# Three DRAM planes with adding scatters in place of five planes with plain ones

## The chip, the cores and the metric

The kernel runs on one core of one Trainium2 chip. The metric is the device time of one execution in microseconds (us), the slowest core's, which here is the only one. The engines are named as in the profile: PE is TensorE (PEld its weight loads), DVE is VectorE, ACT is ScalarE, POOL is GpSimd, SP is SyncE. A trailing q (SPq, ACTq) is the engine's sequencer, which issues DMAs.

## The reference

Two layers, each a residual sum `x + ffn(cond(x))`, over 1,024 tokens of width 128. The change lies in the second one's feed-forward part:

```python
S = jax.nn.sigmoid(xt @ Wg).T                 # 8 experts x 1024 tokens
G, I = jax.lax.top_k(S, k)                    # each expert picks its k = 256 tokens
ex = xt[I]
hid = jax.nn.gelu(jnp.einsum('ekh,ehf->ekf', ex, W1) + b1[:, None, :], approximate=False)
out = (jnp.einsum('ekf,efh->ekh', hid, W2) + b2[:, None, :]) * G[..., None]
new_x = jnp.zeros_like(xt).at[I.reshape(-1)].add(out.reshape(-1, h))
```

Each expert picks 256 different tokens, and one token may be picked by several experts, so the last line adds rows that meet. Within one expert no token appears twice.

## The kernel before

Layer two has eight experts. Expert 7 is computed densely, over all 1,024 tokens, in four units of 256 rows ahead of the others. Experts 0 to 6 are sparse: GpSimd gathers an expert's 256 rows with two indirect DMAs of 128 rows (L480), TensorE transposes them (L801), multiplies them by W1 (L713), ACT applies gelu (L1054), and TensorE multiplies by W2 (L838 in two halves of the contraction; L820 for expert 6, and for the dense units). VectorE then scales the rows and adds the bias: `gated_bias` (L1394) prepares gate times bias, and `score` (L1402) writes the finished rows into `y1`, a ring of four experts that lies in the memory of `x_sb`. The profile therefore calls these rows x_sb. `score(e, h)` writes half h (128 rows) of expert e.

The finished rows must be added at their tokens. Experts 0 to 4 go by DRAM: five planes of 1,024 x 128 floats (512 KB each) are zeroed in good time, GpSimd scatters each expert's rows into a plane of its own with two indirect DMAs (`add`, L487, rows of 512 bytes), SyncE reads the plane back in two halves of 256 KB (L377; the profile calls the destination w_sb), and VectorE adds each half to the running sum `acc` (`take_part`, L1420; 512 columns of 128 partitions at a time; c_tok in the profile). The last plane is added by `take_last` (L1467).

Experts 5 and 6 (four blocks of 128 rows, SPREADS = 4) do not go by DRAM. `thirds_of` and ACT split their rows into three bf16 parts (L1409 and L1412 on VectorE, L1111 and L1114 on ACT), and TensorE spreads them over the tokens with one-hot matrices into two PSUM banks (`spread_out`, L849, 96 matmuls). VectorE adds these banks by `finish` (L1473) in three pieces, each of which is then stored.

Each engine runs its own list in the order written. Around the change it is:

- GpSimd: all 14 gathers, then the scatters of experts 0, 1, 2, 3, 4. Each scatter waits for its half's `score` (semaphore y1_kept).
- SyncE: for each plane it waits until both scatters of that plane have landed (semaphore `added[e]`), then issues the two loads, plane after plane.
- VectorE: gated_bias(1), score(0), the dense sum, and so on, always gated_bias(e+1) ahead of score(e). `take_part(0)` stands behind score(3), `take_part(1)` behind score(4), both ahead of the gated_bias and score of the next expert. After score(6) and its thirds come take_part(2), take_part(3), take_last(0), finish(0), take_last(1), finish(1), finish(2).
- score(4), score(5) and score(6) reuse the y1 places of experts 0, 1 and 2, and wait for `added[0]`, `added[1]` and `added[2]`.
- TensorE: the second half of expert 6's last product waits for score(5, 0), whose PSUM bank it reuses (`pe.wait_ge(y1_kept, NH * (n - HEAD) + h - 2)` in `down_e`).

Of the kernel before, what the change touches and what calls it, by code (L numbers as in the profile page):

```python
# [40 lines left out]
NH = CAP // P  # L41
ROW = C + E
SPARSE = 7
SPREADS = 4
PLANES = 5
DENSE = E - SPARSE
# [68 lines left out]
def adaln_moe(nc, xT, x, first, second, rows, w1, w2, cond_w, gate_w, v1, c1, v2, consts, out):  # L115
    with ExitStack() as ctx:
# [226 lines left out]
        GATHERS_AHEAD = SPARSE  # L343
        SCATTERS = NH * SPARSE - SPREADS
        SUM_BANKS = (5, 3)
        OUT_PIECES = [(0, 4), (4, 6), (6, NC)]
# [28 lines left out]
        def _(sp):  # L375
# [48 lines left out]

            for e in range(PLANES):
                sp.wait_ge(added[e], 16 * min(NH, SCATTERS - NH * e))
                for g in range(2):
                    load(part[e][:, 512 * g:512 * g + 512], plane_of(e, g), part_in[e] if g == 0 else rest_in[e])
            for g, (c0, c1_) in enumerate(OUT_PIECES):
# [7 lines left out]
        def _(pool):  # L437
# [44 lines left out]

            def add(e):
                for h in range(min(NH, SCATTERS - NH * e)):
                    pool.wait_ge(y1_kept, NH * e + h + 1)
                    i = e * NH + h
                    pool.indirect_dma_start(out=plane[e], out_offset=rows_at(idx1, i), in_=y1[:, e % Y1_RING, h],  # L487
                                            in_offset=None).then_inc(added[e], 16)

            pool.wait_ge(warm_idx_ready, 1)  # L490
# [7 lines left out]
            pool.wait_ge(zeroed, 16 * PLANES)  # L498
            for e in range(PLANES):
                add(e)  # L500
                if e + GATHERS_AHEAD < SPARSE:
                    gather1(e + GATHERS_AHEAD)

# [615 lines left out]
        def _(v):  # L1119
# [328 lines left out]
            for e in range(SPARSE):  # L1448
                if e + 1 < SPARSE:
                    gated_bias(e + 1)  # L1450
                for h in range(NH):
                    score(e, h)
                if NH * e >= SCATTERS:
                    thirds_of(e)
                if e == 0:
                    take_dense(0, range(CHUNKS))
                if e == 2:
                    spread_rows()
                if e in (3, 4):
                    take_part(e - 3)  # L1460
            for e in range(2, PLANES - 1):
                take_part(e)

# [11 lines left out]

            take_last(0, part_in[PLANES - 1])
            finish(0)
            take_last(1, rest_in[PLANES - 1])
            finish(1)
# [48 lines left out]
```

## Time and profile before

| | |
|---|---|
| runs | 150.88, 151.21, 157.90 us; median 151.21 |
| profiled execution | 150.44 us |
| its span, first to last instruction | 148.6 us |
| granted TensorE clock, mean | 1.000 |
| busy: PE, PEld, DVE, ACT, POOL | 139.0, 123.0, 94.4, 84.4, 63.2 us |
| DMA packets, bytes | 12997, 26.16 MB |

The profiled execution takes 1.8 us more than its span, for what lies before the first and behind the last instruction. All stretches named below are us from the start of the span. The busy shares are sums over the whole program; the part that the change touches lies in the last 25 us. A scatter's row in the POOL list is the time in which GpSimd issues it; its data lands later.

### The profile page before, as it was taken

How to read it: one execution, taken by the hardware profiler on the slowest of the kernel's cores; microseconds unless marked ns; L12 is line 12 of the kernel's file. 1: busy time of each engine (PE TensorE's matmuls, PEld its weight loads, DVE VectorE, ACT ScalarE, POOL GpSimd, SP SyncE). 2: the span in 40 equal slices, each digit the busy share in tenths (PEclk: the TensorE clock that was granted, in tenths of full speed). 3: DMA queues.
4: the chain of work that ended last, by engine and by line, in shares of the span. 5: the costliest groups of instructions: out<-in, count | busy, mean ns of one | idle time of the engine just before them, and what ended most of it. 6: DMA issues, size and time to landing. Idle time of an engine off the chain costs nothing.

```text
span 148.6 us, 3688 instructions
## 1 busy us (share of the span) xinstructions
PE 139.0 (94%) x1148; PEld 123.0 (83%) x1148; DVE 94.4 (64%) x313; ACT 84.4 (57%) x257; POOL 63.2 (43%) x72
## 2 busy tenths in 40 slices
PE   7999887999999999999999999999998999999980
PEld 3567687999999999984789987778977999999970
DVE  5367965555566555535399876878242497666893
ACT  0677925877777666640168778986326255557500
POOL 5320086754457555553500000002577787777000
PEclk9999999999999999999999999999999999999999
DMA  4997811899999893111810980031022212347544
GB/s 151 332 422 288 238 45 53 291 328 381 401 392 381 297 325 131 35 40 35 234 51 2 386 318 7 0 150 22 19 58 57 59 41 58 126 166 268 171 141 141
DMA packets 12997, 26.16 MB, mean 176 GB/s; under 512 B 2098, under 2 KB 5554, under 8 KB 12594
## 3 DMA queue, kind: packets, MB, share of 16 engines
q1 hardware_dynamic: 10336, 21.53, 41.3%
q0 software_dynamic: 1792, 3.73, 8.2%
q10 hardware_dynamic: 850, 0.66, 1.3%
q8 instruction: 10, 0.16, 0.4%
q14 instruction: 9, 0.07, 0.1%
HBM read 19.98 MB, written 5.93 MB: 174 GB/s over the span
## 4 chain that ended last, share of the span: by engine, by line
PE 69%; DVE 15%; DMA 6%; ACT 3%; issue 3%; POOL 1%; ACTq 1%; DVEq 0%
PE bank L631 13%; PE bank L621 13%; PE bank L713 9%; PE bank L838 7%; PE bank L820 4%; PE bank L585 3%; DMA got<-picked 2%; PE bank L680 2%; PE bank L689 2%; DMA xg<-rows,idx 2%; PE bank L522 2%; PE bank L512 2%; DVE c_tok L1420 2%; PE bank L790 2%; DMA picked<-y,sidx 2%
## 5 line engine op out<-in xcount | busy, mean ns | idle before, releaser
L974 ACT ACTIVATE hT<-bank,w_now 128x128 f32<-128x128 f32 x88 | 25.2, 369 | 11.3 <-PE bank L621 11.3
L1054 ACT ACTIVATE h1T<-bank,c_sb 128x256 f32<-128x256 f32 x44 | 18.3, 472 | 13.9 <-PE bank L713 13.8
L631 PE MATMUL bank<-w_sb,hT 128*128 (+1 forms) x184 | 24.4, 276 | 0.3 <-ACT hT L974 0.3
L621 PE MATMUL bank<-xg,w_now 128*128 (+1 forms) x176 | 23.3, 276 | 0.9 <-ACT xg L958 0.9
L458 POOL DMA_INDIRECT xs<-rows,gidx x15 | 15.2, 1011 | 19.2 <-DVE gidx L1203 9.8
L631 PEld LDWEIGHTS bank<-w_sb,hT 128*128 128x128 f32 x184 | 22.4, 192 | 0.5 <-ACT hT L974 0.5
L621 PEld LDWEIGHTS bank<-xg,w_now 128*128 128x128 f32 x176 | 21.4, 192 | 1.1 <-issue 1.1
L463 POOL DMA_INDIRECT picked<-y,sidx x16 | 15.6, 973 | 10.1 <-DVE y L1250 8.6
L480 POOL DMA_INDIRECT xg<-rows,idx x14 | 14.8, 1056 | 7.1 <-DVE idx L1379 3.5
L713 PE MATMUL bank<-xgT,v_sb 128*128 128x256 f32 x56 | 14.2, 384 | 0.1
L1250 DVE SCALAR_TENSOR_TENSOR y<-bank,pairm,y 128x128 f32 (+1 forms) x23 | 8.1, 351 | 9.6 <-PE bank L631 9.6
L1242 DVE SCALAR_TENSOR_TENSOR y<-b_sb,pairm,y (+1 forms) x23 | 8.1, 352 | 8.6 <-issue 7.9
L492 POOL DMA_INDIRECT xg<-in_x,warm_idx x1 | 1.0, 993 | 27.0 <-DVE gteq L1350 27.0
L838 PEld LDWEIGHTS bank<-v_sb,h1T 128*128 128x128 f32 x96 | 11.6, 192 | 0.3
L487 POOL DMA_INDIRECT plane<-x_sb,idx x10 | 10.4, 1044 | 3.0 <-issue 2.4
L838 PE MATMUL bank<-v_sb,h1T 128*128 128x128 f32 x96 | 11.7, 275 | 0.0
L512 PE MATMUL bank<-ones 128*128 128x512 bf16 x41 | 10.6, 416 | 1.1 <-DVE ones L1136 1.1
L1224 DVE COPY w_now<-w_sb 128x516 f32 (+1 forms) x22 | 10.0, 454 | 2.3 <-issue 2.0
L713 PEld LDWEIGHTS bank<-xgT,v_sb 128*128 128x128 f32 x56 | 9.8, 192 | 1.0 <-ACT xgT L1045 0.2
L820 PE MATMUL bank<-v_sb,h1T 128*128 128x128 f32 x80 | 10.1, 278 | 0.0
L820 PEld LDWEIGHTS bank<-v_sb,h1T 128*128 128x128 f32 x80 | 9.5, 192 | 0.2
L713 PE MATMUL bank<-w_eff,v_sb 128*128 128x256 f32 x32 | 9.2, 395 | 0.0
(214 smaller groups left out, 250.1 us busy)
## 6 DMA issues: line engine op xcount, KB each, us to landing
v_sb<-in_v SPq DMA_DIRECT2D x16, 256.0 KB
cw_sb<-in_cond_w SPq DMA_DIRECT2D x8, 386.5 KB
plane<-y SPq DMA_DIRECT2D x5, 512.0 KB, 5.3
w_sb<-plane SPq DMA_DIRECT2D x10, 256.0 KB, 3.1
w_sb<-in_w SPq DMA_DIRECT2D x2, 1024.0 KB, 7.4
w_sb<-in_w SPq DMA_DIRECT2D x1, 1290.0 KB, 7.5
w_sb<-in_w SPq DMA_DIRECT2D x1, 774.0 KB, 5.3
rows<-row SPq DMA_DIRECT2D x1, 544.0 KB, 3.4
```

Source lines behind the costliest of these rows:

```text
L458: pool.indirect_dma_start(out=xs[:, b % RING], out_offset=None, in_=rows0, in_offset=rows_at(gidx, b)).then_inc(gathered[b % RING], 16)
L463: pool.indirect_dma_start(out=picked, out_offset=rows_at(sidx, b), in_=y0[:, b], in_offset=None).then_inc(scattered, 16)
L480: pool.indirect_dma_start(out=xg[:, i], out_offset=None, in_=rows1, in_offset=rows_at(idx1, i)).then_inc(gathered1[e], 16)
L487: pool.indirect_dma_start(out=plane[e], out_offset=rows_at(idx1, i), in_=y1[:, e % Y1_RING, h], in_offset=None).then_inc(added[e], 16)
L512: pe.matmul(out_bank[:], ones[:], ones[:].unsqueeze(1).to_broadcast([P, 4, P]), start=True, stop=True)
L621: mm = pe.matmul(bank[2 + j % 2][:, P * f:P * f + P], w1_of[:, P * f:P * f + P], xsT[:, bass.ds((j - e) * P, P)], start=True, stop=True)
L631: mm = pe.matmul(bank[6 + j % 2][:, 0:C], hT[:, j % 2, P * f:P * f + P], w2_sb[:, bass.ds(e * (NF * C) + f * C, C)], start=(f == 0), stop= ...
L713: mm = pe.matmul(bank[UP_BANKS[u % 4]][:, CAP * f:CAP * f + CAP], v1_sb[:, e, P * fc:P * fc + P], rows_in, start=True, stop=True)
L820: mm = pe.matmul(bank[y_bank(n, h)][:, C * h:C * h + C], h1T[:, n % 2, f, P * h:P * h + P], v2_sb[:, e, f], start=(f == 0), stop=(f == NF ...
L838: mm = pe.matmul(bank[y_bank(n, h)][:, C * h:C * h + C], h1T[:, n % 2, f, P * h:P * h + P], v2_sb[:, e, f], start=(f == 0), stop=(f == NF ...
L974: ins = act.activation(hT[:, j % 2, P * f:P * f + P], bank[2 + j % 2][:, P * f:P * f + P], ACT.Relu, bias=w1_of[:, F + f:F + f + 1])
L1054: act.activation(h1T[:, n % 2, fc], bank[UP_BANKS[(2 * n + h) % 4]][:, CAP * f:CAP * f + CAP], ACT.Gelu, bias=c1_sb[:, e * NF + fc:e * NF ...
```

## The change

Three planes in place of five. Experts 0 and 1 share plane 0, experts 2 and 3 plane 1, expert 4 has plane 2. Experts 0, 2 and 4 scatter as before (`put_rows`); experts 1 and 3 scatter with `compute_op=ALU.add`, so that the transfer adds their rows to what the plane holds (`add_rows`). Since an adding transfer must not meet the plain one of the same plane, `add_rows(e)` first waits for `added[e - 1]`. GpSimd issues the experts in the order 0, 2, 1, 3, 4. SyncE reads a plane when the last expert of it has landed (1, 3, 4). VectorE takes plane 0 behind score(4), plane 1 after the last thirds, and the two halves of plane 2 one behind the other ahead of the three finishes.

```diff
--- before.py
+++ after.py
@@ -42,7 +42,7 @@
 ROW = C + E
 SPARSE = 7
 SPREADS = 4
-PLANES = 5
+PLANES = 3
 DENSE = E - SPARSE
 
 NJ = P // E
@@ -342,6 +342,9 @@
         W1_EARLY, W2_EARLY = 5, 4
         GATHERS_AHEAD = SPARSE
         SCATTERS = NH * SPARSE - SPREADS
+        PLANE_OF = (0, 0, 1, 1, 2)
+        ADD_ORDER = (0, 2, 1, 3, 4)
+        PLANE_LAST = (1, 3, 4)
         SUM_BANKS = (5, 3)
         OUT_PIECES = [(0, 4), (4, 6), (6, NC)]
 
@@ -422,10 +425,10 @@
             sp.wait_ge(sc_ready, 2)
             load(rows1.rearrange("(p c) d -> p c d", p=P), row[:], rows1_written)
 
-            for e in range(PLANES):
-                sp.wait_ge(added[e], 16 * min(NH, SCATTERS - NH * e))
+            for n, e in enumerate(PLANE_LAST):
+                sp.wait_ge(added[e], 16 * NH)
                 for g in range(2):
-                    load(part[e][:, 512 * g:512 * g + 512], plane_of(e, g), part_in[e] if g == 0 else rest_in[e])
+                    load(part[n][:, 512 * g:512 * g + 512], plane_of(n, g), part_in[n] if g == 0 else rest_in[n])
             for g, (c0, c1_) in enumerate(OUT_PIECES):
                 if g != 1:
                     sp.wait_ge(out_ready, g + 1)
@@ -480,12 +483,20 @@
                     pool.indirect_dma_start(out=xg[:, i], out_offset=None, in_=rows1,
                                             in_offset=rows_at(idx1, i)).then_inc(gathered1[e], 16)
 
-            def add(e):
-                for h in range(min(NH, SCATTERS - NH * e)):
+            def put_rows(e):
+                for h in range(NH):
                     pool.wait_ge(y1_kept, NH * e + h + 1)
                     i = e * NH + h
-                    pool.indirect_dma_start(out=plane[e], out_offset=rows_at(idx1, i), in_=y1[:, e % Y1_RING, h],
+                    pool.indirect_dma_start(out=plane[PLANE_OF[e]], out_offset=rows_at(idx1, i), in_=y1[:, e % Y1_RING, h],
                                             in_offset=None).then_inc(added[e], 16)
+
+            def add_rows(e):
+                pool.wait_ge(added[e - 1], 16 * NH)
+                for h in range(NH):
+                    pool.wait_ge(y1_kept, NH * e + h + 1)
+                    i = e * NH + h
+                    pool.indirect_dma_start(out=plane[PLANE_OF[e]], out_offset=rows_at(idx1, i), in_=y1[:, e % Y1_RING, h],
+                                            in_offset=None, compute_op=ALU.add).then_inc(added[e], 16)
 
             pool.wait_ge(warm_idx_ready, 1)
             pool.wait_ge(gteq_ready, 1)
@@ -496,10 +507,11 @@
             for e in range(GATHERS_AHEAD):
                 gather1(e)
             pool.wait_ge(zeroed, 16 * PLANES)
-            for e in range(PLANES):
-                add(e)
-                if e + GATHERS_AHEAD < SPARSE:
-                    gather1(e + GATHERS_AHEAD)
+            for e in ADD_ORDER:
+                if PLANE_OF.index(PLANE_OF[e]) == e:
+                    put_rows(e)
+                else:
+                    add_rows(e)
 
 
         @block.tensor
@@ -1456,10 +1468,9 @@
                     take_dense(0, range(CHUNKS))
                 if e == 2:
                     spread_rows()
-                if e in (3, 4):
-                    take_part(e - 3)
-            for e in range(2, PLANES - 1):
-                take_part(e)
+                if e == 4:
+                    take_part(0)
+            take_part(1)
 
             def take_last(g, landed):
                 now = acc[:, 512 * g:512 * g + 512]
@@ -1474,8 +1485,8 @@
                                 bank[SUM_BANKS[c0 // 4]][:, o:o + C * (c1_ - c0)], ALU.add).then_inc(out_ready, 1)
 
             take_last(0, part_in[PLANES - 1])
+            take_last(1, rest_in[PLANES - 1])
             finish(0)
-            take_last(1, rest_in[PLANES - 1])
             finish(1)
             finish(2)
```

On **GpSimd**, the end of its list, the ten scatters. Names are as in the text above; plane0 to plane4 are the DRAM planes. Before:

```order
L487 DMA plane0<-x_sb,idx1 1024x128 [waits y1_kept,zeroed]
L487 DMA plane0<-x_sb,idx1 1024x128 [waits y1_kept]
L487 DMA plane1<-x_sb,idx1 1024x128 [waits y1_kept] x2
L487 DMA plane2<-x_sb,idx1 1024x128 [waits y1_kept] x2
L487 DMA plane3<-x_sb,idx1 1024x128 [waits y1_kept] x2
L487 DMA plane4<-x_sb,idx1 1024x128 [waits y1_kept] x2
```

Now:

```order
L490 DMA plane0<-x_sb,idx1 1024x128 [waits y1_kept,zeroed]
L490 DMA plane0<-x_sb,idx1 1024x128 [waits y1_kept]
L490 DMA plane1<-x_sb,idx1 1024x128 [waits y1_kept] x2
L498 DMA plane0<-x_sb,idx1 1024x128 [waits y1_kept,added_0]
L498 DMA plane0<-x_sb,idx1 1024x128 [waits y1_kept]
L498 DMA plane1<-x_sb,idx1 1024x128 [waits y1_kept,added_2]
L498 DMA plane1<-x_sb,idx1 1024x128 [waits y1_kept]
L490 DMA plane2<-x_sb,idx1 1024x128 [waits y1_kept] x2
```

Expert 1's pair moved behind expert 2's, and the pairs of experts 1 and 3 carry a wait for an earlier pair to land.

On **VectorE**, first place: from the plane sum behind score(3) to score(5). part_in and rest_in are the two halves of a plane landing. Before:

```order
L1420 TENSOR_TENSOR c_tok<-c_tok,w_sb 128x512 [waits part_in_0]
L1420 TENSOR_TENSOR c_tok<-c_tok,w_sb 128x512 [waits rest_in_0]
L1394 TENSOR_SCALAR gb<-c2b_sb,xg 128x128 [waits y1_kept,gathered1_5,dve_steps]
L1394 TENSOR_SCALAR gb<-c2b_sb,xg 128x128
L1402 SCALAR_TENSOR_TENSOR x_sb<-bank,xg,gb 128x128 [waits y1_sent,gb_ready,added_0] x2
L1420 TENSOR_TENSOR c_tok<-c_tok,w_sb 128x512 [waits part_in_1]
L1420 TENSOR_TENSOR c_tok<-c_tok,w_sb 128x512 [waits rest_in_1]
L1394 TENSOR_SCALAR gb<-c2b_sb,xg 128x128 [waits y1_kept,gathered1_6,dve_steps]
L1394 TENSOR_SCALAR gb<-c2b_sb,xg 128x128
L1402 SCALAR_TENSOR_TENSOR x_sb<-bank,xg,gb 128x128 [waits y1_sent,gb_ready,added_1] x2
```

Now:

```order
L1406 TENSOR_SCALAR gb<-c2b_sb,xg 128x128 [waits y1_kept,gathered1_5]
L1406 TENSOR_SCALAR gb<-c2b_sb,xg 128x128
L1414 SCALAR_TENSOR_TENSOR x_sb<-bank,xg,gb 128x128 [waits y1_sent,gb_ready,added_0] x2
L1432 TENSOR_TENSOR c_tok<-c_tok,w_sb 128x512 [waits part_in_0]
L1432 TENSOR_TENSOR c_tok<-c_tok,w_sb 128x512 [waits rest_in_0]
L1406 TENSOR_SCALAR gb<-c2b_sb,xg 128x128 [waits y1_kept,gathered1_6,dve_steps]
L1406 TENSOR_SCALAR gb<-c2b_sb,xg 128x128
L1414 SCALAR_TENSOR_TENSOR x_sb<-bank,xg,gb 128x128 [waits y1_sent,gb_ready,added_1] x2
```

The pair of sums ahead of expert 5's bias is gone from there, and the pair behind score(4) now takes the plane that holds experts 0 and 1.

On **VectorE**, second place: all that follows the thirds of expert 6. summed counts the PSUM banks of L849. Before:

```order
L1420 TENSOR_TENSOR c_tok<-c_tok,w_sb 128x512 [waits part_in_2]
L1420 TENSOR_TENSOR c_tok<-c_tok,w_sb 128x512 [waits rest_in_2]
L1420 TENSOR_TENSOR c_tok<-c_tok,w_sb 128x512 [waits part_in_3,dve_steps]
L1420 TENSOR_TENSOR c_tok<-c_tok,w_sb 128x512 [waits rest_in_3]
L1467 TENSOR_TENSOR c_tok<-c_tok,w_sb 128x512 [waits part_in_4,dve_steps]
L1473 TENSOR_TENSOR c_tok<-c_tok,bank 128x512 [waits summed,dve_steps]
L1467 TENSOR_TENSOR c_tok<-c_tok,w_sb 128x512 [waits rest_in_4]
L1473 TENSOR_TENSOR c_tok<-c_tok,bank 128x256 [waits summed,dve_steps]
L1473 TENSOR_TENSOR c_tok<-c_tok,bank 128x256 [waits summed]
```

Now:

```order
L1432 TENSOR_TENSOR c_tok<-c_tok,w_sb 128x512 [waits part_in_1]
L1432 TENSOR_TENSOR c_tok<-c_tok,w_sb 128x512 [waits rest_in_1]
L1478 TENSOR_TENSOR c_tok<-c_tok,w_sb 128x512 [waits part_in_2,dve_steps]
L1478 TENSOR_TENSOR c_tok<-c_tok,w_sb 128x512 [waits rest_in_2,dve_steps]
L1484 TENSOR_TENSOR c_tok<-c_tok,bank 128x512 [waits summed,dve_steps]
L1484 TENSOR_TENSOR c_tok<-c_tok,bank 128x256 [waits summed] x2
```

Two of the six plane sums are gone, and the three finishes (L1473, now L1484) stand together behind the last sum.

## Rows read from the trace of the kernel before

**Rows 1.** The page: the chain that ended last, share of the span by engine.

```profile
PE 69%; DVE 15%; DMA 6%; ACT 3%; issue 3%; POOL 1%; ACTq 1%; DVEq 0%
```

**Rows 2.** The chain of waits, 130 to 149 us: start, duration (us), what.

```profile
135.32 1.35 PE bank L838 x12
...
136.79 0.35 DVE x_sb L1402
...
140.70 1.30 DVE c_tok L1420 x2
...
143.34 0.70 DVE c_tok L1467
```

**Rows 3.** Timeline of POOL: start, duration (us), operation, idle before and its releaser.

```profile
119.61 1.74 POOL L480 DMA_INDIRECT xg<-rows,idx  x1 [0.30 <-DVE x_sb L1402]
...
125.56 0.98 POOL L487 DMA_INDIRECT plane<-x_sb,idx  x1 [0.30 <-DVE x_sb L1402]
126.85 1.15 POOL L487 DMA_INDIRECT plane<-x_sb,idx  x1 [0.30 <-issue]
128.31 0.97 POOL L487 DMA_INDIRECT plane<-x_sb,idx  x1 [0.30 <-issue]
129.58 0.97 POOL L487 DMA_INDIRECT plane<-x_sb,idx  x1 [0.30 <-DVE x_sb L1402]
130.86 1.43 POOL L487 DMA_INDIRECT plane<-x_sb,idx  x1 [0.31 <-issue]
...
133.87 0.97 POOL L487 DMA_INDIRECT plane<-x_sb,idx  x1 [0.30 <-issue]
...
136.42 0.97 POOL L487 DMA_INDIRECT plane<-x_sb,idx  x1 [0.30 <-issue]
```

**Rows 4.** Timeline of SP in short windows: the five pairs of plane loads.

```profile
127.93 0.79 SPq L377 DMA_DIRECT2D w_sb<-plane  x2
...
131.59 0.80 SPq L377 DMA_DIRECT2D w_sb<-plane  x2
...
134.66 0.80 SPq L377 DMA_DIRECT2D w_sb<-plane  x2
...
136.12 0.81 SPq L377 DMA_DIRECT2D w_sb<-plane  x2
...
140.34 1.36 SPq L377 DMA_DIRECT2D w_sb<-plane  x2
```

**Rows 5.** DMA issues with median us to landing; last, L377 alone, 140 to 141 us.

```profile
w_sb<-plane SPq DMA_DIRECT2D x10, 256.0 KB, 3.1
...
xg<-rows,idx POOLq DMA_INDIRECT x14, 2.5
...
plane<-x_sb,idx POOLq DMA_INDIRECT x10, 3.1
...
DMA to landing us min/median/max: 2.8/3.2/3.6
```

**Rows 6.** Timeline of DVE, 108 to 149 us, same columns as rows 3.

```profile
130.75 1.32 DVE L1420 TENSOR_TENSOR c_tok<-c_tok,w_sb 128x512 f32<-128x512 f32 x2 [1.30 <-DMA w_sb<-plane]
...
132.50 0.72 DVE L1402 SCALAR_TENSOR_TENSOR x_sb<-bank,xg,gb 128x128 f32<-128x128 f32 x2
134.45 1.47 DVE L1420 TENSOR_TENSOR c_tok<-c_tok,w_sb 128x512 f32<-128x512 f32 x2 [1.24 <-DMA w_sb<-plane]
135.96 0.48 DVE L1394 TENSOR_SCALAR gb<-c2b_sb,xg 128x128 f32<-128x128 f32 x2
136.79 0.80 DVE L1402 SCALAR_TENSOR_TENSOR x_sb<-bank,xg,gb 128x128 f32<-128x128 f32 x2 [0.35 <-PE bank L838]
...
145.39 0.75 DVE L1473 TENSOR_TENSOR c_tok<-c_tok,bank 128x256 f32<-128x256 f32 x2
```

**Rows 7.** Timeline of PE, 126 to 149 us, same columns.

```profile
136.94 1.95 PE L820 MATMUL bank<-v_sb,h1T 128*128 128x128 f32 x16
...
141.41 2.84 PE L849 MATMUL bank<-w_sb,hT 128*128 128x128 bf16 x48
```

## The prediction

> **What bounds the kernel now.** I read the page's chain first: 69% of it is TensorE and 15% VectorE [rows 1], so an edit pays only where the chain is not a matmul. Then I read that chain in order of time over the last 19 us [rows 2]. TensorE holds it until expert 5's last product (L838, to 136.67). There VectorE takes over: score(5) at 136.79, the exchange of thirds with ACT, then plane sums without a gap from 140.70 (L1420, L1467), and the last finish, which starts at 145.39 and ends at 145.39 + 0.75 = 146.14 [rows 6]. The second half of the spreading matmuls ends at 141.41 + 2.84 = 144.25 [rows 7]. So the last 2 us belong to VectorE's sums, and behind them only the stores are left.
>
> Next the way of the rows through DRAM: POOL's list for the scatters [rows 3], SP's for the loads [rows 4]. An SP pair starts as soon as its plane's second scatter has landed, so the difference of the two starts is the landing time: 127.93 - 125.56 = 2.4 us for expert 0, then 3.3, 3.8, 2.3 and 3.9 for experts 1 to 4 [rows 3, 4]. VectorE starts on the first half of plane 0 at 130.75, which is 2.8 after its load was issued, and on plane 1 at 134.45, 2.9 after [rows 4, 6]. In both cases it was waiting for the DMA. Today these waits do no harm: score(4) and score(5) start at 132.50 and 136.79, and the second even waits 0.35 us for TensorE afterwards [rows 6].
>
> **The change part by part.**
>
> *Zeroing.* Two 512 KB writes are gone, some 15 us before anyone reads a plane. Their cover is the selection work of layer two, which uses none of them. I cost this at nothing; nothing comes late if the cover goes.
>
> *The end of VectorE's list, a gain.* Ahead of the thirds nothing is saved (below). Behind them stood six plane sums and now stand four: plane 1 twice from 140.70 to 142.00, as the row shows for one pair, then the last plane's two, 0.70 each with 0.02 between, to 143.44 [rows 2]. finish(0) needs the first PSUM bank. TensorE's 96 matmuls take 2 x 2.68 us or some 0.057 each, and twelve of them follow that bank, so it is ready at 144.25 - 0.68 = 143.57 [rows 7]. finish(0) ends at 144.3, just as the second bank comes, and the last two take 0.75 [rows 6]: 145.07 against 146.14. **Gain 1.07 us**, if nothing else moves. The end is then TensorE's as much as VectorE's.
>
> *The adding scatters, a loss.* GpSimd's places stay: starts at 125.56, 126.85, 128.31, 129.58, 130.86 [rows 3], now for experts 0, 2, 2, 1, 1. The new wait for added_0 is covered: expert 0 has landed at 127.93 [rows 4], expert 1's turn is at 129.58. Without expert 2's pair in between it would cost 127.93 - 126.84 = 1.1 us. Expert 3's wait for expert 2 is nearly covered: issued at 128.31, landed by 131.6 even at that slot's 3.3, and the turn is at 130.86 + 0.97 + 0.30 = 132.1. I take the plain issue length here, since the 1.43 in that slot lies beside the DVE sum at 130.75 [rows 3, 6], which moves away. Queued behind it are experts 3 and 4; the last scatter starts at 136.0.
>
> What it does cost is where plane 0 becomes readable. Expert 1's second scatter starts at 130.86. A plain one would land after 2.4, the short value, because no plane load runs then any more (3.8 and 3.9 stood beside loads). No row shows an adding transfer. Lower bound of its extra landing time x: 0, a plain scatter. It cannot be a gain, since the same rows still have to be written. Upper bound: the whole of a gather, 2.5 us [rows 5], as if the destination rows were fetched first by a transfer of their own. I take **x = 1.0**, nearer to the part of a gather that is transfer (2.5 less the 0.95 to 1.0 us that POOL's issue takes leaves 1.5) than to the whole. Its extra issue time y on POOL: 0 at least, since gather and scatter rows read alike at 0.97, and 0.76 at most, the longest indirect issue in this stretch (1.74) less 0.98 [rows 3]. I take **y = 0**, where nearly all rows lie. Below zero there is no reason for either.
>
> So: landed 130.86 + 2.4 + 1.0 = 134.3; first half read at 134.3 + 2.8 = 137.1. In VectorE's list this sum now stands ahead of gated_bias(6) and score(5), and it takes 135.96 - 134.45 = 1.51 to the bias and another 0.5 to score(5) [rows 6]. score(5) starts at 137.1 + 2.0 = 139.1 instead of 136.79: **shift 2.3 us**. Who waits: TensorE's second half of expert 6's product, due after 0.98 of the 1.95 us from 136.94 [rows 7], needs score(5, 0); the thirds of expert 5; then the spreading matmuls, which start a fixed 1.9 us after score(5) (141.41 - 2.68 = 138.73 against 136.79). All of the tail moves with it, and the gain of 1.07 is against that moved tail. Plane 1 is no bound: its second scatter at 133.4, 3.9 + 1.0 to land, 2.8 to load gives 141.1, wanted at 140.70 + 2.3 = 143.0. Nor plane 2: its second half landed at 140.70 + 3.6 = 144.3 [rows 4, 5] from a scatter at 136.42, and from one at 136.0 comes at 143.9, wanted at 142.74 + 2.3 = 145.0.
>
> The Trainium skill (DMA: Bandwidth & Descriptors, "Latency and other measured facts") puts the smallest round trip of a DMA to HBM at about 800 ns. By that price for the added read the shift would be 2.1 instead of 2.3 us. No run here shows it yet.
>
> *Stores.* The first piece used to leave 1.4 us ahead of the last; now the three finishes end within 1.1. I take 0.2 us for the crowding; 0 and 0.4 are its ends.
>
> **Sum:** + 2.3 - 1.07 + 0.2 = + 1.4 us, on the profiled execution's 150.44: 151.9. The median of the runs shown lies 0.77 above that execution, so the forecast in its terms is 151.21 + 1.4 = **152.6 us**. In general the sum is 0.4 + x + 2y, as long as plane 2 is in time.
>
> **The rivals.**
>
> *Cheap adding* (x + 2y under 0.4). Everything as above, but the shift is 1.3: + 0.4 us, 151.6. For it: a 64 KB transfer whose rows are as long as before, and landings that scatter by 1.6 us anyway. Against it: the destination has to be read.
>
> *No stall, faster.* The tail gains its 1.07 and the sum comes out as 150.1. Plane 0's sum would have to start by 136.79 - 2.03 = 134.76, so the scatter issued at 130.86 would have to land within 1.1 us. The shortest landing is 2.3. Only an earlier slot could do it, and POOL's slots are 1.3 apart, back to back. Small chance.
>
> *Dear adding, slower by over 2%.* The adding transfer takes longer to issue and to land. The issue counts twice ahead of plane 0 and four times ahead of plane 2. At x = 2.5 and y = 0: + 2.9, 154.1. With y = 0.4 as well: + 3.7, 154.9. With both at their ends: + 4.4, 155.6. Beyond y of about 0.55, plane 2 starts to be late too. It decides from x + 2y = 2.6 on. For it: the landing of a dependent read and write is in no row, and each of the 128 rows is handled separately. Against it: gathers and scatters differ so little.
>
> *The waits in POOL's queue are uncovered, slower.* Were nothing issued in between, each of the two new waits would last up to a full landing less one slot, 3.9 - 1.3 = 2.6 us [rows 3, 4]. Both would put plane 2's second half at 143.9 + 5.2 = 149.1; a sum and the finishes behind it take 0.7 + 0.7 + 0.75, so VectorE would end at 151.3, 5.1 later, and the time would be some 156.5. Against it: expert 2's pair stands in between, expert 0 landed 1.65 us ahead of the first wait, and with the longest landing the second wait is 128.31 + 3.9 - 132.1 = 0.1 us. The Trainium skill (same page, "Anatomy of one DMA") says that most of a transfer's fixed cost is waiting for its completion, which a dependent DMA meets in full; that is the rule behind this rival, and the rows show what covers it.
>
> **Chances.** Forecast (x + 2y from 0.4 to 2.2) 0.54; cheap adding 0.18; dear adding, the part beyond 2% 0.19, the part from 2.2 to 2.6 0.06; no stall 0.02; uncovered waits 0.01. A measurement of this kernel tells about 2%, 3 us, from no change. So faster by over 2%: 0.02, within: 0.79, slower: 0.19. The range takes in x = 0 with a short landing and an execution at the lower end of those shown (150.88 + 0.25 = 151.1) and goes up to x = 2.5 with y = 0.4, 154.9.
>
> **What would show it.** In the changed kernel's profile: an idle of several us on DVE ahead of L1432, released by a plane load, at its second place (right: it starts near 137.1); score(5) right behind at 139.1 (L1414); an idle of PE of about 1.5 us in L820 ahead of the spreading matmuls, which end near 146.6; the last finish 1.2 us later than before. POOL rows of L498 near 0.97 (y), and SP's first pair 3.4 us after the second L498 row (x). No idle on POOL ahead of L498. The forecast is wrong if L1432 starts before 135, or if POOL's issues stretch.

## The result, and the profile after

The changed kernel takes 153.05 us (median of 22 runs) against 151.12 for the kernel before. The ratio is 1.0127, 95% interval 1.0094 to 1.0160: 1.9 us slower, within 2%. The forecast was 152.6 us, + 1.4, with a range from 151.0 to 154.9. The profiled execution of the changed kernel took 153.47 us, its span is 151.7. Each ratio below is against the kernel before, timed on the same chip. Some executions of every kernel take over 1.5% longer than its fastest one; the medians hold them, the ratios and intervals leave them out.

The two traces differ by more than the medians: 153.47 - 150.44 = 3.0 us, against 1.9. So about 1 us of what is read below belongs to these two executions and not to the change.

The timeline of POOL in the changed kernel, from the second of the ten scatters on (start, duration in us, operation, idle before and its releaser), against [rows 3]:

```profile
125.12 0.99 POOL L490 DMA_INDIRECT plane<-x_sb,idx  x1 [0.30 <-issue]
126.42 0.96 POOL L490 DMA_INDIRECT plane<-x_sb,idx  x1 [0.30 <-DVE x_sb L1414]
127.68 1.14 POOL L490 DMA_INDIRECT plane<-x_sb,idx  x1 [0.30 <-issue]
129.12 1.61 POOL L498 DMA_INDIRECT plane<-x_sb,idx  x1 [0.30 <-issue]
131.04 1.59 POOL L498 DMA_INDIRECT plane<-x_sb,idx  x1 [0.30 <-issue]
...
134.81 1.57 POOL L498 DMA_INDIRECT plane<-x_sb,idx  x1 [0.30 <-issue]
136.68 0.99 POOL L490 DMA_INDIRECT plane<-x_sb,idx  x1 [0.30 <-issue]
137.98 0.97 POOL L490 DMA_INDIRECT plane<-x_sb,idx  x1 [0.30 <-issue]
```

The idle ahead of each row is 0.30, ahead of L498 too, so the new waits cost GpSimd nothing. But each adding scatter takes 1.6 us to issue where a plain one takes 0.97. From the second scatter of expert 0 to the last one it is now 137.98 - 125.12 = 12.9 us, against 136.42 - 125.56 = 10.9 before.

The page's line on GpSimd's DMA queue (packets, MB, share of 16 engines) shows the same from the other side. In the kernel before it reads 1792 packets for the same 3.73 MB.

```profile
q0 software_dynamic: 2240, 3.73, 9.4%
```

448 packets came in for 4 scatters of 128 rows, 112 each, and no bytes.

The timeline of DVE in the changed kernel, same columns, against [rows 6]:

```profile
137.38 1.33 DVE L1432 TENSOR_TENSOR c_tok<-c_tok,w_sb 128x512 f32<-128x512 f32 x2 [3.32 <-DMA w_sb<-plane]
138.75 0.48 DVE L1406 TENSOR_SCALAR gb<-c2b_sb,xg 128x128 f32<-128x128 f32 x2
139.15 0.60 DVE L1414 SCALAR_TENSOR_TENSOR x_sb<-bank,xg,gb 128x128 f32<-128x128 f32 x2
...
142.85 1.29 DVE L1432 TENSOR_TENSOR c_tok<-c_tok,w_sb 128x512 f32<-128x512 f32 x2
145.86 1.42 DVE L1478 TENSOR_TENSOR c_tok<-c_tok,w_sb 128x512 f32<-128x512 f32 x2 [1.72 <-DMA w_sb<-plane]
147.31 1.35 DVE L1484 TENSOR_TENSOR c_tok<-c_tok,bank 128x512 f32<-128x512 f32 x3
```

There are two waits for a plane load. The first, 3.32 us, is the one that was forecast: VectorE idles for plane 0 and score(5) follows at 139.15. The second was not: after plane 1, VectorE stands 1.72 us for plane 2, the last one.

The timeline of PE in the changed kernel, same columns, against [rows 7]:

```profile
137.79 1.06 PE L832 MATMUL bank<-v_sb,h1T 128*128 128x128 f32 x8
139.64 1.13 PE L832 MATMUL bank<-v_sb,h1T 128*128 128x128 f32 x8 [0.79 <-DVE x_sb L1414]
140.97 2.84 PE L861 MATMUL bank<-w_sb,y 128*128 128x128 bf16 x48 [0.21 <-DVE w_sb L1424]
143.65 2.84 PE L861 MATMUL bank<-w_sb,hT 128*128 128x128 bf16 x48
```

TensorE waits for score(5, 0) between the halves of expert 6's product, and ends the spreading at 146.49. That is still ahead of VectorE's last sum, which ends at 147.28. So the chain of waits in this execution (start, duration, what) does not pass through TensorE any more. It runs back through the last scatter into GpSimd's list:

```profile
131.04 1.59 POOL plane L498
132.63 0.30 issue
132.94 1.57 POOL plane L498
...
137.98 3.56 DMA plane<-x_sb,idx
141.53 0.02 issue
141.55 4.21 DMA w_sb<-plane
...
145.86 0.70 DVE c_tok L1478
```

Without the wait for plane 2, VectorE's plane sums would end at 144.14 + 0.02 + 1.42 = 145.6. Twelve matmuls follow the first bank, so it is ready 0.7 us before 146.49, at 145.8, and the finishes would then end near 147.2 (an estimate from these rows). They end at 147.31 + 1.35 = 148.66. In this execution the late last plane makes 1.4 us. The granted clock of TensorE is no part of it: it reads 1.00 in every stretch up to 149 us. The mean of 0.992 comes from 149 to 151.7, where it reads 0.56 and TensorE has nothing left to do.

### The profile page after: what moved, and what is told of

Its sections match the earlier page's. It is cut to its first block, busy times and chain, and to the rows that moved or that the text cites. A ratio compares the mean times of both kernels' runs of the same rounds, so it can differ in the third digit from the quotient of the medians.

```text
span 151.7 us, 3679 instructions
## 1 busy us (share of the span) xinstructions
PE 139.6 (92%) x1148; PEld 123.1 (81%) x1148; DVE 91.8 (61%) x309; ACT 84.3 (56%) x257; POOL 64.2 (42%) x72
## 3 DMA queue, kind: packets, MB, share of 16 engines
q0 software_dynamic: 2240, 3.73, 9.4%
## 4 chain that ended last, share of the span: by engine, by line
PE 59%; DVE 12%; DMA 11%; POOL 6%; issue 5%; ACT 2%; POOLq 1%; ACTq 1%; DVEq 0%
PE bank L633 13%; PE bank L643 13%; PE bank L725 6%; PE bank L850 3%; DMA w_sb<-plane 3%; DMA got<-picked 3%; POOL plane L498 3%; PE bank L597 3%; PE bank L692 2%; DMA plane<-x_sb,idx 2%; DMA xg<-rows,idx 2%; PE bank L701 2%; POOL xg L483 2%; PE bank L534 2%; PE bank L524 2%
## 5 line engine op out<-in xcount | busy, mean ns | idle before, releaser
L483 POOL DMA_INDIRECT xg<-rows,idx x14 | 14.0, 1001 | 7.1 <-issue 3.7
L832 PE MATMUL bank<-v_sb,h1T 128*128 128x128 f32 x80 | 10.3, 279 | 0.8 <-DVE x_sb L1414 0.8
L832 PEld LDWEIGHTS bank<-v_sb,h1T 128*128 128x128 f32 x80 | 9.6, 192 | 1.1 <-issue 1.0
L524 PEld LDWEIGHTS bank<-ones 128*128 128x128 bf16 x41 | 4.1, 104 | 5.9 <-issue 1.1
```

Of the source, the lines that this page charges most:

```text
L483: pool.indirect_dma_start(out=xg[:, i], out_offset=None, in_=rows1, in_offset=rows_at(idx1, i)).then_inc(gathered1[e], 16)
L524: pe.matmul(out_bank[:], ones[:], ones[:].unsqueeze(1).to_broadcast([P, 4, P]), start=True, stop=True)
L832: mm = pe.matmul(bank[y_bank(n, h)][:, C * h:C * h + C], h1T[:, n % 2, f, P * h:P * h + P], v2_sb[:, e, f], start=(f == 0), stop=(f == NF ...
```

## The experiments

Ten kernels were run. After reading the trace of the changed kernel I had two theories. A, later called C: GpSimd's longer issue makes the last plane late. B: the restructuring alone costs, as score(5) now waits for plane 0. Behind the first four kernels came D: only expert 1's adding matters, because score(5) waits for it. Ahead of the last two came E: TensorE's clock falls behind its longer wait.

Where rows of experts 0 or 2 are overwritten and not added to, the kernel's result lacks them; such a kernel only prices the adding.

### Adding alone, in the kernel before

```diff
-                                            in_offset=None).then_inc(added[e], 16)
+                                            in_offset=None, **kind).then_inc(added[e], 16)
```

with `kind = dict(compute_op=ALU.add) if e in (1, 3) else {}`.

> The kernel before with one thing changed: the scatters of experts 1 and 3 add to their own, zeroed planes. Five planes, order and sums stay. Theory A (the adding transfer is dear on GpSimd: 1.6 us to issue against 0.97, and 1.0 us longer from issue to landing, as in the changed kernel's trace): POOL's four L487 rows of experts 1 and 3 read near 1.6, the last scatter starts about 2.1 to 2.5 us later (138.5 to 138.9), score(5) starts 1 to 1.5 us later because plane 1 lands later, and the end moves by +1.6 to +2.5 us (ratio 1.011 to 1.017). Theory B (the price of adding hardly matters, what costs is that VectorE waits for plane 0 ahead of score(5)): within 0.3 us of before.

Measured: ratio 1.0076 (1.0034 to 1.0119), + 1.2 us. That is more than theory B's 0.3, and less than theory A's + 1.6 to + 2.5, whose lower end the interval (+ 0.5 to + 1.8 us) still holds. The last scatter starts at 138.35, just before the 138.5 of A. From the timeline of DVE in this kernel:

```profile
137.82 0.80 DVE L1403 SCALAR_TENSOR_TENSOR x_sb<-bank,xg,gb 128x128 f32<-128x128 f32 x2 [0.31 <-PE bank L839]
...
144.50 1.29 DVE L1421 TENSOR_TENSOR c_tok<-c_tok,w_sb 128x512 f32<-128x512 f32 x2 [1.50 <-DMA w_sb<-plane]
```

score(5) starts 1.0 us later than before, but plane 1 is not the reason: it waits for TensorE, which was 1.0 us later in this execution (expert 5's last product at 136.18, not 135.16). What the adding left is the 1.50 us wait for plane 3 behind the thirds. From this kernel's chain of waits:

```profile
135.16 5.06 DMA plane<-x_sb,idx
```

This is the second scatter of expert 3. It starts 1.3 us later than before (133.87), which is the queue. It takes 5.06 us to land where the plain one took 2.25 [rows 3, 4], which is not the queue. So here the longer landing has its share in the late plane. Adding costs 1.2 us (0.5 to 1.8) without any change of planes, waits or order.

### The changed kernel without the adding

```diff
-                                            in_offset=None, compute_op=ALU.add).then_inc(added[e], 16)
+                                            in_offset=None).then_inc(added[e], 16)
```

> The changed kernel, but experts 1 and 3 overwrite rows instead of adding them, so rows of experts 0 and 2 are lost where they meet. Waits, order, planes and sums stay. Theory A: POOL's rows go back to 0.97, the last scatter starts 2.5 us earlier than in the changed kernel, plane 2 is no longer late, score(5) starts about 1 us earlier; what is left is the shift of score(5) against the kernel before, so +0.4 us against before (ratio 1.001 to 1.005), some 1.5 us faster than the changed kernel. Theory B: as slow as the changed kernel, within 0.3 us (ratio near 1.013).

Measured: ratio 0.9973 (0.9929 to 1.0017). Theory B falls, and A's 1.001 to 1.005 meets the interval only at its upper end. All else of the change (three planes, four fewer half sums, the waits, the order, plane 0 ahead of score(5)) costs nothing that can be measured. Against the changed kernel's 1.0127 the adding makes 1.5%, 2.3 us. From the timeline of POOL in this kernel:

```profile
133.05 0.97 POOL L498 DMA_INDIRECT plane<-x_sb,idx  x1 [0.30 <-issue]
...
135.59 0.97 POOL L490 DMA_INDIRECT plane<-x_sb,idx  x1 [0.30 <-issue]
```

And from the timeline of DVE in the same kernel:

```profile
135.79 1.38 DVE L1432 TENSOR_TENSOR c_tok<-c_tok,w_sb 128x512 f32<-128x512 f32 x2 [2.00 <-DMA w_sb<-plane]
137.20 0.48 DVE L1406 TENSOR_SCALAR gb<-c2b_sb,xg 128x128 f32<-128x128 f32 x2
137.60 0.60 DVE L1414 SCALAR_TENSOR_TENSOR x_sb<-bank,xg,gb 128x128 f32<-128x128 f32 x2
...
142.63 1.42 DVE L1478 TENSOR_TENSOR c_tok<-c_tok,w_sb 128x512 f32<-128x512 f32 x2
144.38 1.35 DVE L1484 TENSOR_TENSOR c_tok<-c_tok,bank 128x512 f32<-128x512 f32 x3 [0.34 <-PE bank L861]
```

The last scatter is 2.4 us earlier than in the changed kernel, score(5) 1.55 us earlier, plane 2 no longer makes anyone wait, and the finishes wait 0.34 us for TensorE, as the forecast's end of the list has it.

### Plane 0 summed later

The changed kernel with `take_part(0)` behind the thirds of expert 6, where `take_part(1)` stands.

```diff
-                if e == 4:
-                    take_part(0)
+            take_part(0)
             take_part(1)
```

> The changed kernel with the sum of plane 0 behind the thirds of expert 6, so that nothing stands ahead of score(5). Theory A: the spreading matmuls end 1.5 to 2.3 us earlier, but the last plane's second half lands as late as before this edit (POOL's list), so the time stays within 0.3 us of the changed kernel (ratio 1.010 to 1.016). Theory B (the shift of score(5) sets the time): 1.3 us or more faster than the changed kernel, ratio 1.004 or less.

Measured: ratio 1.0191 (1.0117 to 1.0264). It is not faster, against theory B. It is, if anything, slower than the changed kernel; the intervals overlap, so that part stays open. Its traced execution (155.33 us) gives a lead and no proof: score(5) starts at 136.87, as in the kernel before, and the spreading ends at 144.32, but VectorE waits for three plane loads, 4.3 us in all, and the last scatter, a plain one, takes 6.28 us to land, against 3.56 in the changed kernel. So an earlier score(5) was worth nothing here, with the last plane late.

### Both: plain rows, and plane 0 later

Both edits above at once:

```diff
-                                            in_offset=None, compute_op=ALU.add).then_inc(added[e], 16)
+                                            in_offset=None).then_inc(added[e], 16)
...
-                if e == 4:
-                    take_part(0)
+            take_part(0)
             take_part(1)
```

> Both edits at once: experts 1 and 3 overwrite rows instead of adding, and plane 0 is summed behind the thirds of expert 6. Theory A: both causes are gone, the time is that of the kernel before within 0.3 us (ratio 0.998 to 1.002): six sums behind the thirds as there. A third theory (fewer planes or the new waits on GpSimd cost or gain by themselves) would leave a difference here: over +0.5 us for waits, under -0.5 us for the two planes not zeroed and not read.

Measured: ratio 1.0040 (1.0003 to 1.0077), + 0.6 us against the + 0.3 allowed. The mark of the third theory for the waits, + 0.5, is passed, but these waits stand in the kernel with plain rows too, which is at 0.9973. What differs between these two kernels is only the place of one plane's sum. Their intervals overlap, so a difference in time is not shown, but the DVE timeline shows what moved:

```profile
133.04 0.48 DVE L1406 TENSOR_SCALAR gb<-c2b_sb,xg 128x128 f32<-128x128 f32 x2
136.51 0.80 DVE L1414 SCALAR_TENSOR_TENSOR x_sb<-bank,xg,gb 128x128 f32<-128x128 f32 x2 [2.99 <-PE bank L850]
...
140.42 2.62 DVE L1432 TENSOR_TENSOR c_tok<-c_tok,w_sb 128x512 f32<-128x512 f32 x4
143.07 1.42 DVE L1477 TENSOR_TENSOR c_tok<-c_tok,w_sb 128x512 f32<-128x512 f32 x2
144.52 1.35 DVE L1483 TENSOR_TENSOR c_tok<-c_tok,bank 128x512 f32<-128x512 f32 x3
```

VectorE idles 2.99 us where the sum could have stood, and has six half sums behind the thirds again. In both traces it ends at nearly the same point, 145.87 here and 145.73 there, although TensorE was 0.86 us earlier here (134.87 and 135.73). With plain rows, the wait for plane 0 ahead of score(5) buys work that then lies in an idle stretch, and costs nothing that shows.

### One adding expert at a time

The changed kernel, where only expert 1, or only expert 3, adds:

```diff
+                kind = dict(compute_op=ALU.add) if e == 1 else {}
...
-                                            in_offset=None, compute_op=ALU.add).then_inc(added[e], 16)
+                                            in_offset=None, **kind).then_inc(added[e], 16)
```

> The changed kernel, but only expert 1 adds; expert 3 overwrites, so rows of expert 2 are lost where they meet. Theory C (the longer issue of the adding scatters on GpSimd pushes back the last scatter, and with it plane 2, whichever expert adds): each adding scatter costs 0.62 us of queue, so the last scatter starts 1.25 us earlier than in the changed kernel and the time falls by 1.0 to 1.3 us: ratio to before 1.003 to 1.007, half way. Theory D (the adding of expert 1 alone matters, since score(5) waits for its plane): as slow as the changed kernel, ratio 1.011 to 1.015.

> The mirror of the last: only expert 3 adds, expert 1 overwrites, so rows of expert 0 are lost where they meet. Theory C: POOL's queue is as long as in e5_only1_adds, plane 2 as late, ratio again 1.003 to 1.007, although score(5) starts about 1 us earlier than there. Theory D: nothing of the cost is left, ratio 0.996 to 0.999 as in e2_plain_rows.

Measured: 1.0075 (1.0026 to 1.0123) with expert 1 alone, 1.0095 (1.0045 to 1.0145) with expert 3 alone. Theory D asked for at least 1.011 and for at most 0.999. The first is within its interval, the second is not, so D falls. Both point values lie between the kernels with none and with both adding, as C wants, both above C's 1.007 but with that inside their intervals.

The two traces do not bear out C's mechanism as cleanly. With expert 1 alone GpSimd's last scatter starts at 136.62, 1.36 us earlier than in the changed kernel, as C says. But then plane 2 is in time and the end waits for TensorE:

```profile
144.33 1.42 DVE L1479 TENSOR_TENSOR c_tok<-c_tok,w_sb 128x512 f32<-128x512 f32 x2
147.54 1.35 DVE L1485 TENSOR_TENSOR c_tok<-c_tok,bank 128x512 f32<-128x512 f32 x3 [1.80 <-PE bank L862]
```

With expert 3 alone the last scatter starts at 138.05, where C had it near 136.7, and VectorE waits for both halves of plane 2, 0.97 and 0.55 us. This is not the queue's doing: one of the plain scatters had to wait 1.60 us for its rows, in an execution where TensorE's granted clock had fallen long before the change's part (columns: stretch; length; busy PE, PEld, DVE, ACT, POOL with counts; PEclk; DMA share; GB/s):

```profile
127.73 0.96 POOL L490 DMA_INDIRECT plane<-x_sb,idx  x1 [1.60 <-DVE x_sb L1415]
115.00:118.00 3.00, 3.00 (x19) 2.55 (x18) 0.76 (x2) 1.95 (x5) 2.21 (x3) 0.55 0.21 49
```

### All ten scatters adding, in the kernel before

```diff
-                    kind = dict(compute_op=ALU.add) if e in (1, 3) else {}
+                    kind = dict(compute_op=ALU.add) if e in range(PLANES) else {}
```

against the first experiment.

> The kernel before with all ten scatters adding to their own zeroed planes. Theory C, priced from the 0.62 us of each issue: the last scatter starts 5.8 to 6.2 us later than before (near 142.4), and the end follows it, + 4.5 to + 6 us, ratio 1.030 to 1.040 (the first 1 to 1.5 us of lateness are hidden behind VectorE's sums). Theory D: only the shift of score(5) by the later plane 1, + 1 to + 3 us, ratio 1.007 to 1.020.

Measured: ratio 1.0289 (1.0217 to 1.0361), + 4.4 us, just under C's + 4.5 (C's 1.030 lies inside the interval), and above D's 1.020. The last scatter starts at 141.05, 4.6 us later than before and 1.3 us earlier than C had it: 1.1 us of that because the first scatter starts at 123.08, not 124.20. GpSimd's ten issues take 1.56 us or more each. Its queue packets go to 2912, again 112 more for each adding scatter.

### GpSimd adds two planes in SBUF

A version meant to be faster than the kernel before: plain scatters, five planes; GpSimd adds plane 3 to plane 2 after its last scatter, and VectorE sums the result once. On GpSimd:

```diff
+            for g in range(2):
+                for e in (2, 3):
+                    pool.wait_ge((part_in, rest_in)[g][e], 16)
+                half_of = part[2][:, 512 * g:512 * g + 512]
+                pool.tensor_tensor(half_of, half_of, part[3][:, 512 * g:512 * g + 512], ALU.add).then_inc(paired[g], 1)
```

On VectorE `take_part(2)` and `take_part(3)` give way to two sums that wait for `paired`.

> A version meant to be faster than the kernel before: five planes and plain scatters as there, but GpSimd, idle after its last scatter, adds plane 3 to plane 2 in SBUF (two operations of 128x512), so VectorE has four sums behind the thirds, not six. Theory C says that the end is then set by the last plane's second half (landed at 144.3 in the trace of before) with one sum and one finish behind it: 0 to 0.4 us faster, ratio 0.997 to 1.0. If GpSimd's additions take over 1.5 us each, VectorE waits for them and it is slower than before, ratio 1.003 or more.

Measured: ratio 1.0003 (0.9935 to 1.0072), no gain. Its two additions take 2.55 us in all (1.3 each), and from the timeline of DVE:

```profile
139.66 2.62 DVE L1418 TENSOR_TENSOR w_sb<-w_sb 128x128 bf16<-128x128 f32 x2
142.20 0.60 DVE L1408 SCALAR_TENSOR_TENSOR x_sb<-bank,xg,gb 128x128 f32<-128x128 f32 x2
```

In the profiled execution of this kernel two 128x128 operations, 0.3 us each elsewhere, span 2.62 us just while GpSimd's additions run from 139.58 to 142.13, and TensorE waits 0.79 us for them ahead of the spreading. That this is where VectorE's saving goes is read from one execution, whose granted clock had also fallen to 0.66 between 115 and 118 us; no run isolates it.

### GpSimd's time without the adding

Plain scatters in the changed kernel, and a memset behind each of the four:

```diff
-                                            in_offset=None, compute_op=ALU.add).then_inc(added[e], 16)
+                                            in_offset=None).then_inc(added[e], 16)
+                    pool.memset(w1_now[:, e // 2 * NH + h], 0.0)
```

> The changed kernel with plain scatters for experts 1 and 3 (rows of experts 0 and 2 are overwritten where they meet), and behind each of these four a GpSimd memset of 128x516 that nobody reads, near 0.5 to 0.6 us each. It puts the adding scatters' time on GpSimd back without their transfers. If the price is the queue alone (theory C), the last scatter starts where it does in the changed kernel and the time is the changed kernel's: ratio to before 1.010 to 1.014. If the adding transfers themselves (their longer way to landing and what they do to the loads beside them) make up most of it, it stays near e2_plain_rows: ratio 0.997 to 1.003. By the landings seen (3.4 us with adding against 2.4, of which 0.6 is issue) I expect some 0.4 us less than the changed kernel: 1.008 to 1.011.

Measured: ratio 1.0123 (1.0076 to 1.0169), the changed kernel's ratio without a single adding transfer. From the timeline of POOL in this kernel:

```profile
130.97 0.98 POOL L498 DMA_INDIRECT plane<-x_sb,idx  x1 [0.17 <-issue]
131.95 0.54 POOL L500 MEMSET w_now<- 128x516 f32 x1
...
137.31 1.16 POOL L490 DMA_INDIRECT plane<-x_sb,idx  x1 [0.30 <-issue]
```

And from the timeline of DVE in the same kernel:

```profile
144.30 0.69 DVE L1479 TENSOR_TENSOR c_tok<-c_tok,w_sb 128x512 f32<-128x512 f32 x1 [1.24 <-DMA w_sb<-plane]
145.86 0.69 DVE L1479 TENSOR_TENSOR c_tok<-c_tok,w_sb 128x512 f32<-128x512 f32 x1 [0.88 <-DMA w_sb<-plane]
```

With the queue stretched, VectorE again waits for both halves of the last plane, and for plane 0 3.34 us, against 2.00 with plain rows. The fill was a little short: the last scatter starts at 137.31, 0.7 us earlier than in the changed kernel, where I had expected it at the same place, and 1.7 us later than with plain rows. GpSimd's time on its queue alone is enough for a loss of 0.8 to 1.7%. Whether the longer landing adds to it in the changed kernel, this interval is too wide to say.

### TensorE kept busy in its wait

```diff
-            for h in range(NH):
-                down_e(UNITS - 1, h)
+            down_e(UNITS - 1, 0)
+            keep_warm(bank[2], 4)
+            down_e(UNITS - 1, 1)
```

> The changed kernel with four bf16 matmuls of 512 columns in TensorE's wait ahead of the second half of expert 6's product (about 0.9 us of work into a bank that nobody reads). In the trace of e5_only1_adds the granted clock fell to 0.50 for 3 us behind a wait of TensorE at this place, and one half of the spreading took 4.30 us, not 2.84. If such falls make part of the changed kernel's cost in some of its executions (theory E), fewer executions lie above 153 us and the ratio falls by 0.2 to 0.5%, to 1.008 to 1.011. If not, the ratio stays at 1.011 to 1.015, since the filled wait is not on the path.

Measured: ratio 1.0084 (1.0049 to 1.0118), against the changed kernel's 1.0094 to 1.0160. The point value is where theory E has it, but the intervals overlap, so this is a hint. Of its 12 executions 3 lie above 153 us, of the changed kernel's 22 there are 11, timed on another chip. What raised the question is an execution with a granted clock that fell. These are stretches of the kernel where only expert 1 adds, an execution of 153.71 us (columns as above):

```profile
138.00:140.00 2.00, 0.21 (x2) 0.24 (x3) 1.74 (x6) 0.32 (x2) 0.00 (x0) 1.00 0.71 203
...
141.00:144.00 3.00, 2.88 (x28) 2.91 (x29) 2.77 (x9) 1.14 (x4) 0.00 (x0) 0.50 0.45 148
```

After 2.35 us of TensorE waiting for score(5) the granted clock was 0.50 of full, 1.2 GHz, over 3 us of the spreading, and its first half took 4.30 us, not 2.84. In the profiled execution of the changed kernel the same wait was 0.79 us and the clock stayed at 1.00. How often this happens in the changed kernel is not shown.

The trace of the filled wait shows something else. All four scatters add, and from its second scatter to its last GpSimd takes as long as in the changed kernel (137.31 - 124.45 = 12.9 us). Its rows of DVE are:

```profile
136.89 1.34 DVE L1433 TENSOR_TENSOR c_tok<-c_tok,w_sb 128x512 f32<-128x512 f32 x2 [3.51 <-DMA w_sb<-plane]
...
143.70 1.42 DVE L1479 TENSOR_TENSOR c_tok<-c_tok,w_sb 128x512 f32<-128x512 f32 x2
145.45 1.35 DVE L1485 TENSOR_TENSOR c_tok<-c_tok,bank 128x512 f32<-128x512 f32 x3 [0.34 <-PE bank L861]
```

Nobody waits for plane 2 here. Its last scatter landed after 2.5 us, not 3.6, and its first half was loaded in 3.4 us, not 4.2. The chain that ends last is now plane 0's: its late load, score(5), the spreading, the finishes. So the adding lengthens two chains that are nearly equal, one by plane 0 and one by the last plane. Which of them ends last differs between executions.

## Why the prediction was right, and where it missed

The time, the direction and the range held. The chain that the forecast named, by plane 0 and score(5), is real and would have ended near 147.2 in the traced execution (forecast: 146.14 - 1.07 + 2.3 = 147.4). But it did not set that execution's end: the last plane did, which the forecast had called no bound. That the time came out so near is in part luck. Step by step:

- **The wait for plane 0 ahead of score(5)** came as worked out: the sum at 137.38 (forecast 137.1), score(5) at 139.15 (139.1), with TensorE waiting in L832 behind it. But in that execution TensorE itself ran later, expert 5's product from 136.01 against 135.16 before. So the real shift against TensorE was about 1.5 us, not 2.3.
- **The waits on GpSimd cost nothing**: 0.30 idle ahead of L498, as forecast. The rival of uncovered waits, behind which the Trainium skill's "Anatomy of one DMA" stood (DMA: Bandwidth & Descriptors), did not come up. Here expert 2's pair filled the time in which expert 0's rows landed.
- **The extra issue time y** is the step that missed: 0.61 us per adding scatter, not 0. I took the value where nearly all rows lay, and all rows were plain copies. The bound (0.76) held for these four rows.
- **The extra landing x** was too large in its turn. From issue to landing the second adding scatter of expert 1 took 134.45 - 131.04 = 3.4 us, and the plain one in the same place of the kernel with plain rows 132.85 - 130.50 = 2.35. Of that 1.05, 0.6 is the issue, so x is 0.4. Plane 0 was ready to load at 134.45 (forecast 134.3) by errors that cancel: x + 2y is 1.6, not 1.0, and GpSimd's scatters began 0.44 us earlier in this execution (125.12, not 125.56). The Trainium skill (DMA: Bandwidth & Descriptors, "Latency and other measured facts") has 800 ns for the smallest round trip to HBM; read as the price of the extra fetch, that is twice the 0.4 of this pair of traces. Nor is x one number: the adding scatters of the changed kernel land after 3.3 to 3.8 us, and one in the first experiment took 5.06.
- **Plane 2 is no bound**: missed as a consequence. Four longer issues add up on the last scatter, the text put the turning point at y of about 0.55, and y was 0.61. VectorE waited 1.72 us for plane 2. The load itself was slow there, too: 4.2 us from 141.55, against 2.8 to 3.6 for the last pair before [rows 5]. With it and a landing of 3.56 us the plane came late; with 3.4 and 2.5 us, in the kernel with the filled wait, it did not. No run isolates that part.
- **The sum behind the thirds** (gain 1.07): the kernel with plain rows ends VectorE at 145.73. That is the 145.07 of the forecast plus its shift of 0.81 (score(5) at 137.60 against 136.79), within 0.2 us. In the changed kernel the wait for plane 2 covers it.
- **Crowding of the stores** was under-sized: 0.2 forecast. From VectorE's end to the span's end it was 148.6 - 146.14 = 2.5 us before, and 3.0 in the changed kernel (151.7 - 148.66) and in the one with plain rows (148.7 - 145.73): 0.5.

With the measured terms the forecast's own formula, 0.4 + x + 2y, gives 0.4 + 0.4 + 1.2 = + 2.0 us, against + 1.9 measured. The formula holds only as long as plane 2 is in time, and in the traced execution it was not, so this agreement proves nothing. Of the rivals, cheap adding is out (x + 2y is 1.6), and dear adding had the right mechanism with a smaller size. Two of the chances were put in the wrong place: no stall, at 150.1, would be within 2% and not faster by over 2%, and uncovered waits, at 156.5, belong to slower.

What stays open: how much of the 1.9 us each of the two chains makes over all executions, how much the landing, the slow last load and TensorE's clock add, and why moving plane 0's sum later read slower than the changed kernel.

## What to carry to other kernels

Here the accumulating scatters moved work from VectorE to GpSimd's queue. Price such a change by the queue first: multiply the extra issue time by the number of such transfers ahead of the last one on that queue, and look at who waits for that last one. When an operation is in no row, give its issue time a range of its own, apart from its landing, since it counts as many times as there are transfers while the landing counts once. A wait ahead of critical work may be cheap if it moves work into an engine's idle stretch. When two chains end within a microsecond of each other, read more than one execution before naming the one that bounds.

## What the runs showed of the hardware

- An indirect scatter of 128 rows of 512 bytes takes GpSimd 0.97 us to issue as a copy in most rows (up to 1.47), and 1.56 to 1.64 us in most rows with `compute_op=add` (up to 1.98). Adding makes 112 more packets on GpSimd's queue (1792, 2240 and 2912 packets with none, four and ten adding) and the same bytes.
- From the start of its issue, an adding scatter landed after 3.3 to 3.8 us in the changed kernel, and after 5.06 in one case in another. The same last plain scatter landed after 2.5, 3.6, 3.9 and 6.3 us in four traces (filled wait, changed kernel, before, plane 0 summed later).
- GpSimd's addition of 128x512 floats in SBUF takes 1.3 us. Two VectorE operations of 128x128 that take 0.3 us each elsewhere spanned 2.62 us beside it, in one execution.
- TensorE's granted clock fell from 1.00 to 0.50 behind a wait of 2.35 us (only expert 1 adding), and to 0.50 between 115 and 117 us behind one of 1.63 us for a gather (only expert 3 adding). Behind the wait of 0.79 us in the changed kernel it stayed at 1.00. In the first case 48 matmuls took 4.30 us, not 2.84.
- From VectorE's last sum to the end of the span it was 2.5 us where the three finishes had a plane sum between them (before, adding alone) and 3.0 where they stood together (changed, plain rows, plain rows with plane 0 later). The first and the last store were issued closer together there; that the stores' crowding is the cause is not isolated.
